# Attention of a ViT tower: fp16 projection parts, one-pass pi, logits in four 32-column groups

**Profile.** One profiled execution on the slowest core, in us unless ns is written; L12 is line 12 of the kernel. 1 busy time (PEld: TensorE's weight loads), 2 busy tenths in 40 slices (PEclk: granted clock), 3 DMA queues, 4 the chain that ended last, 5 costly groups with the idle time before them and its releaser, 6 DMA issues.

```text
span 914.1 us, 14652 instructions
## 1 busy us (share of the span) xinstructions
PE 846.2 (93%) x5338; PEld 630.1 (69%) x5339; DVE 528.0 (58%) x954; ACT 400.9 (44%) x541; POOL 115.8 (13%) x138
## 2 busy tenths in 40 slices
PE   4989998998998899997999688999999999998998
PEld 4989998998994335535876455666667666665666
DVE  6699998998985635457518875333333332323343
ACT  5698987978875312122243453222222222221211
POOL 0000000000003000001140101113521111107700
PEclk9999999999998759887899999999999999999999
DMA  9611111121208000000299001311111111102301
GB/s 348 182 59 57 34 53 39 50 87 45 70 29 303 1 0 0 0 0 24 80 301 230 15 1 50 100 36 34 40 36 34 40 36 34 40 14 74 86 17 35
DMA packets 25409, 62.05 MB, mean 68 GB/s; under 512 B 4624, under 2 KB 12836, under 8 KB 25248
## 3 DMA queue, kind: packets, MB, share of 16 engines
q1 hardware_dynamic: 15024, 41.79, 15.7%
q0 software_dynamic: 4160, 10.58, 4.0%
q10 hardware_dynamic: 6192, 9.24, 2.8%
HBM read 53.98 MB, written 7.61 MB: 67 GB/s over the span
## 4 chain that ended last, share of the span: by engine, by line
PE 63%; DVE 20%; ACT 11%; issue 4%; DMA 2%; POOL 1%; DVEq 0%; SPq 0%; ACTq 0%; POOLq 0%
PE ps L1581 15%; PE ps L1594 9%; PE ps L1469 7%; PE ps L1373 6%; PE ps L1484 5%; PE ps L1308 4%; DVE split L852 4%; PE ps L1417 4%; DVE feat L845 4%; PE ps L1390 3%; ACT split L610 3%; PE ps L1588 3%; PE ps L1326 3%; ACT feat L601 2%; DVE ex L1158 2%
## 5 line engine op out<-in xcount | busy, mean ns | idle before, releaser
L1581 PE MATMUL ps<-ex,sx_t 128*128 x600 | 142.6, 379 | 4.8 <-issue 3.7
L1326 PE MATMUL ps<-w,split 128*128 (+1 forms) x1536 | 130.3, 246 | 12.2 <-DVE split L852 12.2
L1326 PEld LDWEIGHTS ps<-w,split 128*128 128x128 f16 x1536 | 126.1, 98 | 17.2 <-issue 13.7
L1308 PE MATMUL ps<-w_tok_sb,feat 128*128 (+1 forms) x704 | 119.1, 329 | 14.2 <-ACT feat L601 13.2
L1308 PEld LDWEIGHTS ps<-w_tok_sb,feat 128*128 128x128 f32 x704 | 115.5, 192 | 14.0 <-issue 14.0
L1469 PE MATMUL ps<-x,sh 128*128 128x512 f16 (+2 forms) x600 | 117.8, 340 | 0.0
L1232 DVE TENSOR_SCALAR sx_t<-ps 128x256 f16<-128x256 f32 x40 | 17.0, 425 | 152.8 <-PE ps L1574 152.8
L1581 PEld LDWEIGHTS ps<-ex,sx_t 128*128 128x128 f16 x600 | 58.6, 98 | 63.0 <-issue 10.6
L1484 PE MATMUL ps<-sh_dn,sh_h 128*128 128x192 f32 x384 | 74.4, 338 | 17.5 <-DVE sh_h L1165 16.7
L789 ACT COPY hid_t<-ps 128x768 f32<-128x768 f32 x40 | 32.0, 799 | 127.1 <-PE ps L1588 127.1
L1594 PE MATMUL ps<-ex_dn_sb,hid_t 128*128 x480 | 84.7, 326 | 1.0 <-ACT hid_t L789 1.0
(11 more groups left out here) (206 smaller groups left out, 1019.0 us busy)
## 6 DMA issues: line engine op xcount, KB each, us to landing
stage<-gu SPq DMA_DIRECT2D x36, 320.0 KB, 3.1
ex_raw<-gu SPq DMA_DIRECT2D x8, 768.0 KB, 21.0
ex_raw<-gu SPq DMA_DIRECT2D x16, 384.0 KB, 23.3
ex_dn_sb<-ex_dn SPq DMA_DIRECT2D x8, 576.0 KB, 13.0
x_sb<-x_t SPq DMA_DIRECT2D x8, 512.0 KB, 7.5
w_tok_sb<-w_tok ACTq DMA_DIRECT2D x1, 4032.0 KB, 17.5
slots_y<-sy ACTq DMA_DIRECT2D x40, 96.0 KB, 1.6
rows_x<-xn POOLq DMA_DIRECT2D x4, 512.0 KB, 6.6
```

The source lines that it names most:

```text
L1308: ins = mm(ps[:, j, 0:D], feat[slot_][:, which, j * P:(j + 1) * P], flat[:, bass.ds((3 * t + i) * 2 * D + which * D, D)], start=first and ...
L1326: ins = mm(ps[:, j, D:2 * D], split[i - 1][:, low, which, j * P:(j + 1) * P], weights(w_low, which), start=False, stop=last and which == 1 ...
L1581: ins = mm(ps[:, 3 * n + q, :], sx_t[n][:, x, k], ex16[:, bass.ds(e * SPLIT + at_, PIECE)], start=m == 0, stop=m == 4)
```

**Starting point.**

| what | us |
|---|---|
| median of 3 runs | 915.7 (913.67 to 918.71) |
| the profiled execution, its time | 916.03 |
| the profiled execution, its span in the trace | 914.1 |
| PE busy in the span | 846.2 (93%) |
| VectorE, ScalarE, GpSimd (POOL) busy | 528.0, 400.9, 115.8 |
| attention: PE's first transpose at | 275.0 |
| first, second and third loop round begin on PE at | 304.6, 351.0, 385.1 |
| last output product of the loop ends at | 419.6 |
| mean granted TensorE clock, share of full | 0.955 |

**Reference program.**

```python
h = tok(x); h = concat([cls_tok, h], axis=1)           # B=4, 512 tokens + 1 class token, D=192
h = h + attn(layernorm(h)); h = h + ffn(layernorm(h))
def attn(x):                                           # 12 heads of 64 channels, INNER = 768
    w = (x @ w_qkv).reshape(b, n, h, -1).transpose(0, 2, 1, 3)
    norm = jnp.sqrt(jnp.sum(w * w, axis=2, keepdims=True))      # over the tokens
    w_normed = w / jnp.maximum(norm, 1e-12)
    logits = jnp.sum(w_normed * w_normed, axis=-1) * temp
    Pi = jax.nn.softmax(logits, axis=-1)
    Pi_norm = Pi / (jnp.sum(Pi, axis=-1, keepdims=True) + 1e-08)
    dots = jnp.einsum('bhn,bhnd->bhd', Pi_norm, w * w)[:, :, None, :]
    out = -(w * Pi[..., None]) / (1.0 + dots)
    return out.transpose(0, 2, 1, 3).reshape(b, n, -1) @ w_out + b_out
```

**Change tried.**

- Projection: the weights are scaled by a power of two and cut into fp16 parts (128 channels high, 128 low, and a tail of 64 with high and low stacked on 128 partitions). A chunk takes five fp16 products over 128 partitions instead of two fp32 products over 96. ScalarE and VectorE take the scale out.
- For that, ScalarE squares the weights in the token stage (128x1536), VectorE makes the scale there, GpSimd scales and cuts them (five operations); the tokens' low parts are made by VectorE (batch 0) and by GpSimd (batches 1 to 3).
- Logits: chunk c writes to PSUM partitions of its own 32-column group c % 4, with 32 columns of left operand and a tile position; the temperature is in the left operand. Softmax works on 128 partitions straight from PSUM, and the division by its sum moves to a factor per channel.
- Pi: rows 0 to 15 of a group hold the low part, rows 16 to 31 the high part, so one product spreads both.
- The scaling and cutting of the first shared expert's weights moves from VectorE, ahead of the first softmax, to GpSimd (18 operations). The first batch's projection is interleaved with the transposes of the others, and its copy is VectorE's. VectorE's layer-norm statistics of a batch move one round later. The loops of PE and VectorE over batches are unrolled.

```diff
-            def project(b, chunks):
+            def head_products(out, c, tok):
+                at_ = slice(c * P, (c + 1) * P)
+                for n, (part, x, k) in enumerate(((0, 0, 0), (0, 1, 0), (1, 0, 0), (2, 0, 1), (2, 1, 1))):
+                    ins = mm(out, qkv16[:, part, at_], x16[:, x, k, tok], start=n == 0, stop=n == 4)
+                return ins
+
+            def project(b, chunks, first=False):
...
-                    for k in range(2):
-                        ins = mm(ps[:, c % 2, :], w_qkv_sb[:, k, c * P:(c + 1) * P], xn_t[:, k, bass.ds(b * SEQ, SEQ)],
-                                 start=k == 0, stop=k == 1)
-                    ins.then_inc(s_q, 1)
+                    head_products(ps[:, c % 2, :], c, bass.ds(b * SEQ, SEQ)).then_inc(s_q, 1)
...
             def logits(b, again=True):
                 pe.wait_ge(s_nl, b + 1)
                 for c in range(CH):
-                    mm(ps[0:NH, 3, :], norm_lhs[:, c], w_sq[:, half_, c], start=c == 0, stop=c == CH - 1)
+                    rows = slice(c % GROUPS * GROUP, (c % GROUPS + 1) * GROUP)
+                    mm(ps[rows, 3, :], norm_lhs[:, c], w_sq[:, b % 2, c], start=c < GROUPS, stop=c + GROUPS >= CH,
+                       tile_position=(0, c % GROUPS * GROUP))
...
             def spread_pi(b, chunks=range(CH)):
...
-                    mm(ps[:, 6 + c % 2, :], spread_r[:, c], pi_high[:], start=True, stop=False)
-                    mm(ps[:, 6 + c % 2, :], spread_r[:, c], pi_low[:], start=False, stop=True).then_inc(s_pb, 1)
+                    mm(ps[:, 6 + c % 2, :], spread_r[:, c], pi_parts[:], start=True, stop=True).then_inc(s_pb, 1)
...
             def softmax(b):
                 dve.wait_ge(s_lg, b + 1)
-                nc.vector.tensor_scalar(lg[:, 0:SEQ], ps[0:NH, 3, :], temp_sb[:], None, ALU.mult)
-                link(nc.vector.tensor_scalar(lg[:, SEQ:SEQ + 1], ps[0:NH, 2, 32:33], temp_sb[:], None, ALU.mult))
-                nc.vector.tensor_reduce(soft[:, 0:1], lg[:], AX_X, ALU.max, negate=True).then_inc(s_mx, 1)
+                nc.vector.tensor_reduce(soft[:, 0:1], logits_sb, AX_X, ALU.max, negate=True).then_inc(s_mx, 1)
                 dve.wait_ge(s_exp, b + 1)
-                link(nc.vector.reciprocal(soft[:, 2:3], soft[:, 1:2]))
-                link(nc.vector.tensor_scalar(pi[:, 0:SEQ + 1], pi[:, 0:SEQ + 1], soft[:, 2:3], None, ALU.mult))
-                link(nc.vector.tensor_copy(pi_high[:], pi[:, 0:SEQ]))
-                nc.vector.tensor_tensor(pi_low[:], pi[:, 0:SEQ], pi_high[:], ALU.subtract).then_inc(s_pi, 1)
+                link(nc.vector.tensor_copy(pi_high[:], pi[:, 3:]))
+                nc.vector.scalar_tensor_tensor(out=pi_parts[:], in0=pi_high[:], scalar=valid_sb[0:ROWS_PI, NT:], in1=pi[:, 3:],
+                                               op0=ALU.mult, op1=ALU.subtract).then_inc(s_pi, 1)
...
@@ ScalarE, token stage @@
+                if trip == QKV_FROM:
+                    qkv_squares()
@@ VectorE, token stage @@
+                if trip == QKV_FROM + 1:
+                    dve.wait_ge(s_qkvsq, 1)
+                    over_partitions(qkv_norm, qkv_column, qkv_row, qkv_peak, s_qkvpeak)
+                if trip == QKV_FROM + 3:
+                    dve.wait_ge(s_qkvpeakd, 32)
+                    scales(qkv_peaks, qkv_root, qkv_up, qkv_down, X_UP, s_qkvup)
@@ GpSimd, token stage @@
+            nc.gpsimd.tensor_scalar(qkv_raw[:], qkv_raw[:], qkv_up[:], 1.0, ALU.mult, ALU.mult).then_inc(s_qkv16, 1)
+            pool.wait_ge(s_qkv16, 1)
+            nc.gpsimd.tensor_copy(qkv16[:, 0], qkv_raw[:, 0]).then_inc(s_qkv16, 1)
+            nc.gpsimd.tensor_copy(qkv16[:, 2], qkv_raw[:, 1]).then_inc(s_qkv16, 1)
...
+            nc.gpsimd.tensor_tensor(qkv16[:, 1], qkv_raw[:, 0], qkv16[:, 0], ALU.subtract).then_inc(s_qkv16, 1)
```

More of the change, by code:

```diff
@@ L1 @@
-from contextlib import ExitStack, contextmanager
+from contextlib import ExitStack
 import numpy as np
@@ L24 @@
 TPB = SEQ // P
-KH = D // 2
 TAIL = D - P
@@ L38 @@
 HPC = P // DH
+ROWS_PI = P
+GROUPS = 4
+GROUP = P // GROUPS
+SECOND = GROUP // 2
+LOWS0 = NT - TPB - 1
 NE, NS = 8, 2
@@ L62 @@
 SPLIT_FROM = 12
+QKV_FROM = TRIPLES + 1
+QKV_STEPS = 5
 class Chain:
     def __init__(self, eng, sem):
-        self.eng, self.sem, self.count, self.loops = eng, sem, 0, 0
+        self.eng, self.sem, self.count = eng, sem, 0
     def __call__(self, ins):
@@ L73, in __call__ @@
         self.count += 1
[L74 to L86, removed]
+        self.eng.wait_ge(self.sem, self.count)
 def vit_tower(nc, x_t, freqs, w_tok, cls4, w_qkv, temp, w_out, b_out, gate_t, gu, sh_dn, ex_dn,
@@ L215, in vit_tower @@
         token_down, o = at("token_down", [P, 1], o)
+        qkv_raw, o = at("qkv_raw", [P, 2, INNER], o)
+        qkv_norm, o = at("qkv_norm", [P, 1], o)
+        qkv_column, o = at("qkv_column", [P, BLOCK], o)
+        qkv_row, o = at("qkv_row", [P, BLOCK], o)
+        qkv_peak, o = at("qkv_peak", [P, 1], o)
+        qkv_peaks, o = at("qkv_peaks", [P, P // BLOCK], o)
+        qkv_root, o = at("qkv_root", [P, 1], o)
+        qkv_up, o = at("qkv_up", [P, 1], o)
+        peak_column, o = at("peak_column", [P, BLOCK], o)
+        peak_row, o = at("peak_row", [P, BLOCK], o)
+        peak, o = at("peak", [P, 1], o)
         assert o <= limit - NT * WIDE * 4
@@ L275, in vit_tower @@
         s_attnw = sem("attention_weights_loaded")
+        s_qkv = sem("qkv_weights_loaded")
+        s_qkvsq = sem("qkv_weight_norm_taken")
+        s_qkvpeak = sem("qkv_weight_peaks_ready")
+        s_qkvpeakd = sem("qkv_weight_peaks_moved")
+        s_qkvup = sem("qkv_weight_scale_ready")
+        s_qkv16 = sem("qkv_weight_parts_made")
+        s_first = sem("first_group_low_columns_ready")
+        s_w0 = sem("first_projection_copied")
         s_own = sem("vector_constants_ready")
@@ L508, in _, with low_columns @@
         def _(pool):
-            pool.wait_ge(s_attnw, 16 * 6)
+            pool.wait_ge(s_qkvpeak, 1)
+            pool.dma_start(peaks[2].rearrange("(p a) -> p a", a=1), qkv_peak[0:P:BLOCK, :]).then_inc(s_qkvpeakd, 16)
+            pool.wait_ge(s_qkvpeakd, 16)
+            pool.dma_start(qkv_peaks[:], peaks[2:3].to_broadcast([P, P // BLOCK])).then_inc(s_qkvpeakd, 16)
+            pool.wait_ge(s_qkvup, 1)
+            nc.gpsimd.tensor_scalar(qkv_raw[:], qkv_raw[:], qkv_up[:], 1.0, ALU.mult, ALU.mult).then_inc(s_qkv16, 1)
+            pool.wait_ge(s_qkv16, 1)
+            nc.gpsimd.tensor_copy(qkv16[:, 0], qkv_raw[:, 0]).then_inc(s_qkv16, 1)
+            nc.gpsimd.tensor_copy(qkv16[:, 2], qkv_raw[:, 1]).then_inc(s_qkv16, 1)
+            pool.wait_ge(s_qkv16, 2)
+            nc.gpsimd.tensor_tensor(qkv16[:, 1], qkv_raw[:, 0], qkv16[:, 0], ALU.subtract).then_inc(s_qkv16, 1)
+            pool.wait_ge(s_qkv16, 4)
+            nc.gpsimd.tensor_tensor(qkv16[TAIL:, 2], qkv_raw[TAIL:, 1], qkv16[TAIL:, 2], ALU.subtract).then_inc(s_qkv16, 1)
+            def low_columns(n, g):
+                for j, t in enumerate(tiles_of(g, n == 1)):
+                    at_, r = order(n, g) + j, tile_rows(t)
+                    pool.wait_ge(s_xnt, n * NT + at_ + 1)
+                    nc.gpsimd.tensor_tensor(x16[:, 1, :, columns(t)], cols_sb[:, ring(n, at_), :, 0:r], x16[:, 0, :, columns(t)],
+                                            ALU.subtract).then_inc(s_xl, 1)
+            for g in range(1, B):
+                low_columns(0, g)
+            pool.wait_ge(s_attnw, 16 * 5)
             for g in range(B):
@@ L514, in _, with split_high, split_tail @@
                     nc.gpsimd.tensor_tensor(h_res[0:r, t], h_res[0:r, t], bias_sb[0:r, :], ALU.add).then_inc(s_hb, 1)
+            def split_high(i, p, done):
+                raw, (high, low) = sh_raw[i][:, 0, p * PIECE:(p + 1) * PIECE], halves(i, p)
+                nc.gpsimd.tensor_scalar(raw, raw, w_up[:], 1.0, ALU.mult, ALU.mult).then_inc(done, 1)
+                pool.wait_ge(done, 3 * p + 1)
+                nc.gpsimd.tensor_copy(high, raw).then_inc(done, 1)
+                pool.wait_ge(done, 3 * p + 2)
+                nc.gpsimd.tensor_tensor(low, raw, high, ALU.subtract).then_inc(done, 1)
+                pool.wait_ge(done, 3 * p + 3)
+            def split_tail(i, p, done):
+                raw, both, before_ = sh_raw[i][:, 1, p * PIECE:(p + 1) * PIECE], tail(i, p), 3 * (ROW_PIECES + p)
+                nc.gpsimd.tensor_scalar(raw, raw, w_up[:], 1.0, ALU.mult, ALU.mult).then_inc(done, 1)
+                pool.wait_ge(done, before_ + 1)
+                nc.gpsimd.tensor_copy(both, raw).then_inc(done, 1)
+                pool.wait_ge(done, before_ + 2)
+                nc.gpsimd.tensor_tensor(both[TAIL:], raw[TAIL:], both[TAIL:], ALU.subtract).then_inc(done, 1)
+                pool.wait_ge(done, before_ + 3)
+            pool.wait_ge(s_shw[0], 16 * 4)
+            pool.wait_ge(s_up, 1)
+            for p in range(ROW_PIECES):
+                split_high(0, p, s_split[0])
+            for p in range(ROW_PIECES):
```

(93 more changed lines are left out.)

164 lines of the change are left out of this document (69 added, 95 removed).

**Predicted.** The prediction took PE to bound attention through all three loop rounds. Later rounds -14, first round -15, start -4 and token stage +3 summed to -30 us, giving 886 us, range 870 to 902.

**Effect.** The edit saved 3.3% of the run time.

The changed kernel takes 885.5 us (median of 4 runs, 884.5 to 885.7); the kernel before took 915.1 us beside it. The ratio is 0.967, with a 95% interval of 0.964 to 0.970: 3.3% faster. The profiled execution has a span of 883.3 us where it was 914.1.

A forecast was written before the change was run, and what follows sets the result against it.

The forecast's parts named there:

- a chunk falls from 2.57 to about 1.6 us, and VectorE takes over: Attention chunks: PE would need 1.45 us, VectorE about 1.5, so VectorE bounds; 1.0 us saved on each of 18 chunks.
- the column groups overlap, and the logits shrink to a third: Attention logits, 8.09 us a round: overlap cuts them to about a third; waiting for VectorE's scaled weights makes it 4 us.
- 7 us saved in each later round: Loop rounds two and three: each takes about 27 us instead of 34.1, 7 saved twice.
- the first round saves 15 us: First loop round, which ran at half clock: about 31 us instead of 46, 15 saved.
- the start gives 4 us: Ahead of the rounds: first projection and softmax, no longer behind the shared weights' cut, give 4 us despite later bias additions.
- the token stage pays 3 us: Token stage: about 3 us more for the scaling and for GpSimd working beside VectorE.
- The way to slower, 935 us: Attention rounds: PE at half clock, column groups not overlapping; 46 us a round, kernel about 935 us; slower given 0.03.

**Why the prediction came out right, and where it was wrong.**

The forecast was 886 us by a sum of -30; 885.5 was measured, and the traces give -30.8. The forecast direction and the main mechanism hold: PE bounded attention, and less work on PE in its rounds shortened them. The sum does not hold term by term, and that its total fits is in part luck. The two later rounds were put at 14 us saved and gave 24.4, the token stage at 3 us paid and paid 11.2; with opposite signs they cancelled, together with a first round that saved 11.4 us instead of 15. Two stretches that the sum left out, the last attend (2.5 us less) and the feed-forward part (2.5 more), cancelled as well.

**The main cause.** The kernel is faster because PE does less in attention, in two places: the projection takes five fp16 products a chunk instead of two fp32 ones, and the logits' products run side by side in four column groups. With the projection alone back in fp32 the kernel took 896.6 us instead of 885.5. With the logits alone back in products over the full width it took 898.6. With both back it took 912.6, a ratio of 1.000 (0.998 to 1.002) to the kernel before. With pi alone spread in two passes again it took 885.7, so the single pass, which the change is also named for, gives nothing measurable in the total beside the other two. The saving of those two parts lies in the start of attention and in rounds two and three. Round one is another matter: with both parts undone it took 33.1 us, less than the 35.0 with them, where the kernel before had 46.4. The kernel before had half clock there (0.50 from 310 to 340 us), the one with both undone full clock (1.00 from 300 to 395). Which piece of the rest of the change moved the clock is not shown.

**Step: a chunk falls from 2.57 to about 1.6 us, and VectorE takes over.** Right in kind, too long in size. The projection's five fp16 products took 1.08 us (1.05 forecast, though five times the 0.20 it names are 0.98), one spreading pass 0.23 (0.4 forecast), and a chunk came back on PE after 1.31 to 1.5 us, 1.39 on average. VectorE's wait for the spreading passes fell from 26.8 to 1.5 us. But VectorE does not bound the chunk alone: ScalarE was as busy (4.74 of 5 us against 4.80), and PE had only 0.08 us of slack in a chunk. With pi in two passes the chunk took 1.56 us and PE had none.

**Step: the column groups overlap, and the logits shrink to a third.** Right: in round two twelve records took 1.9 us where the full-width ones took 5.42 at full clock, 2.9 times as fast. Six chunks in four groups need two turns, so three times is the most that this layout can give. The Trainium skill, page "TensorEngine Tiling (Array Packing)", section "Theoretical Speedup", says up to four times for a dimension of at most 32; the trace agrees within what six chunks allow.

**Step: 7 us saved in each later round.** Mis-sized: they fell from 34.1 and 34.5 to 21.6 and 22.6 us, 12.5 and 11.9 saved. The sum has a slip here: it names 1.0 us saved on each of six chunks and 4 us for the logits and the wait behind them where the logits had taken 8.09, which is 10 us a round and not 7. With 10 the whole sum would have been -36 and the forecast 880 us. The rest of the miss is size. In round two the six chunks gave 7.1 us (1.39 us each, not 1.6). From the start of the logits to the output product it was 2.8 us and not 4 (355.48 to 358.25), where it had been 8.4, so that gave 5.6. Undoing the projection alone gave a later round 6.5 and 5.5 us back (28.1), undoing the full overlap of the logits alone 5.4 and 4.5 (27.0 and 27.1). The logits had taken 8.09 us and not 5.42 because the clock was granted at half for part of them (0.53 from 370 to 375 us), behind a gap of 1.3 us on PE. The gap alone does not decide that: with both parts undone PE stood idle for 1.2 us ahead of round two's logits, and the clock stayed at 1.00.

**Step: the first round saves 15 us.** It saved 11.4 (46.4 to 35.0). Two things took from it. VectorE stood idle for 4.9 us ahead of the first attend, for GpSimd's 17 bias additions, which now come behind 12 low-part subtractions. The prediction had seen that they come later, but priced them ahead of the rounds and put nothing for them in the round. And the clock was granted at 0.83 to 0.52 from 310 to 325 us. Two other kernels in which VectorE still waited 3.3 us for the additions had round one at 31.2 and 31.6 us, which is the forecast saving of 15; they were granted 0.87 to 1.00 in the 10 us in which most of their chunks ran. With the wait moved, round one took 27.8 us and the kernel 877.9.

**Step: the start gives 4 us.** It gave 6.2 (31.4 to 25.2). The prediction put this down to the first softmax no longer standing behind the cutting of the shared weights, and that was not tested. The two main parts reach into the start too: it took 36.0 us with the projection back in fp32 and 30.1 with full-width logits.

**Step: the token stage pays 3 us.** Wrong by 8: it pays 11.2 (273.1 to 284.4). Two causes, each shown by a run. First, ScalarE's squares of the expert weights were put between the two halves of each trip, a part of the diff that I had not read as a cost: with the old order the stage ended 4.4 us earlier, and the kernel took 878.4 us. Second, the preparation of the projection weights: without it the stage ended 6.3 us earlier. Together that is 10.7 of the 11.2; with the code of the stage unchanged its end still moved by up to 1.1 us (284.4 to 285.5). Of the 6.3, 3.9 fall where GpSimd works beside VectorE, VectorE's own scale operations of about 1 us included. Timeline of the changed kernel:

```profile
220.33 1.97 POOL L531 TENSOR_SCALAR qkv_raw<-qkv_raw,qkv_up 128x1536 f32<-128x1536 f32 x1 [25.75 <-DVE qkv_down L973]
220.92 2.45 DVE L900 SCALAR_TENSOR_TENSOR feat<-x_sb,freq_sb,turns 128x1024 f32<-128x1024 f32 x1
...
225.86 2.55 DVE L900 SCALAR_TENSOR_TENSOR feat<-x_sb,freq_sb,turns 128x1024 f32<-128x1024 f32 x1
...
227.41 2.50 POOL L538 TENSOR_TENSOR qkv<-qkv_raw,qkv 64x768 f16<-64x768 f32 x1
228.44 2.02 DVE L903 TENSOR_SCALAR feat<-feat 128x1024 int32<-128x1024 int32 x1
...
231.16 1.28 DVE L900 SCALAR_TENSOR_TENSOR feat<-x_sb,freq_sb,turns 128x1024 f32<-128x1024 f32 x1
```

The same operation takes 2.45 and 2.55 us while GpSimd works and 1.28 us after it. VectorE is what the token stage waits for, so from one trip's high part at 214.98 to the one at 233.22 it took 18.2 us; without the preparation the same stretch took 14.35 (214.01 to 228.36). The Trainium skill, page "SBUF — State Buffer", section "SBUF: two separate sides", says that a GpSimd operation that reads SBUF and a VectorE operation with two SBUF inputs take turns at one pair of ports, the later one waiting for the earlier one's whole instruction. The trace agrees in size: VectorE's operation is longer by 1.2 to 1.3 us, no more than one of GpSimd's (1.3 to 2.5 us). It does not tell taking turns from sharing.

**The way to slower, 935 us.** It was that PE, now waiting in each chunk, would be granted half the clock in all rounds while the column groups did not overlap. It did not come. The clock was granted at 1.00 from 345 to 375 us although PE now waits in each chunk, and the column groups overlapped. The waits were short: PE was busy for 28.0 of those 30 us. Its own terms, 24 us more in the later rounds and 4 less at the start, make 936 and not 935. In the first round, where PE had stood idle, half clock did appear (0.52 from 320 to 325 us).

**What to carry to other kernels.**

Price a faster engine by what ends the wait next: once two cuts had taken PE to about VectorE's and ScalarE's 1.4 us a chunk, a third cut of 0.23 us of PE's work a chunk gave 0.17 in the chunk and nothing that the total showed. Add the terms of a sum up again: here 6 and 4 had become 7. Read every hunk of a diff against the stage it sits in, reorderings too: a 0.72 us operation moved ahead of the one that feeds the bound engine cost 4.4 us over the stage. Work handed to GpSimd is not free where VectorE is the bound, and what is queued behind it (here the bias additions) may be waited for far away.

**What the runs showed of the hardware.**

- Four 32-column groups ran side by side for fp32 operands on 128 partitions: 1.9 us for twelve records at full clock, where twelve full-width records took 5.42.
- The clock in attention changed the time of the same code by several us: twelve full-width records took 5.42 us at 1.00 and 7.1 to 8.1 with part of them at half clock, and round one, with the clock falling at other times, took 35.0, 31.6 and 31.2 us in three kernels that differ there at most by a second pass of pi.
- The feed-forward part, untouched by every edit, took 453.6 to 458.3 us from its first down product to the end, and the changed kernel had the longest. Its granted clock from 800 to 870 us was 0.95; in the kernel with the bias wait moved (454.0 us) it was 1.00. Over all kernels the two go together: 453.6 to 454.0 us at 1.00, 455.8 to 456.2 at 0.98 or 0.99, and 458.3 at 0.95. So of the 7.6 us that the kernel with the wait moved gained, 4.3 are shown only as lying there, and so are 2.1 of the 7.1 us of the old norm order. That the clock's stretches at half explain them was read from the windows, not tested. Differences of some 4 us between kernels of this size should be looked for in the stage that was edited before they are believed.
